# A Fourier-feature attention phase in pairs of 1024-wide tiles with 32-row angle strips

## What was changed

The features phase is written anew. The other phases stay as they are, and so does the arithmetic of rounding, fraction, absolute value, sine and cosine.

- Angles: two tiles form a pair, 1024 columns wide in one PSUM buffer, so a block has 16 pairs. Each angle product uses only the 32 rows of its head group (K and Q rows of a strip against the same rows of a projection table of 128 x 512 instead of 128 x 2048); the two products of a pair use neighbouring strips.
- ScalarE, VectorE: every operation on a pair has 1024 columns. The rounding of even pairs stays on ScalarE, that of odd pairs goes to VectorE.
- Contractions: both sides are issued for two pairs at once, with the four column groups innermost. The products of keys and values are turned back with two 128 x 128 transposes in place of eight, and ScalarE copies only the blocks that belong to a head, into a tile that was zeroed once.
- Norms: the stream's norm and the attention's input norm come from one variance, with the second root argument scaled by (1 + 1e-5) and a matching offset. Roots are computed on a 128 x 12 tile for both norms of the next block and the norm of the tail of the block before, and spread over the tokens by a product of the constant matrix with a diagonal tile.
- Order: the blocks are unrolled. During block i the slots between its pairs hold the norm and the projections of block i+1 and the tail of block i-1. The last query contraction of a block is issued in the first slot of the next. All of x is loaded once, and the output has two buffers.

```diff
+PAIRS = 16
...
+        PB, PBF = sb("proj_blocks", [P, BLK]), sb("proj_scaled", [P, BLK])
+        IDENT, MEAN = sb("ident", [P, P]), sb("mean_sel", [P, P])
+        HALFPI = sb("half_pi", [P, 1])
+        X = sb("x", [P, NBLK, BLK])
+        X2N, YN = sb("x_normed", [P, BLK]), sb("y_normed", [P, BLK])
+        Y = [sb(f"y{k}", [P, BLK]) for k in range(2)]
+        QT, KT = ([sb(f"{x}_t{k}", [P, BLK]) for k in range(2)] for x in ("q", "k"))
+        VP = sb("v_padded", [P, 2, 4, 4, 4, 32])
+        NR, RR, RA = (sb(x, [P, 2, 2 * BLK]) for x in ("rounded", "fraction", "fraction_abs"))
+        FT = sb("features", [P, 2, 4, 2, BLK])
+        KVS = sb("kv_t", [P, 2, 2 * P])
+        KVP = sb("kv", [P, 2, 2, 4, P])
+        AT = sb("attn_t", [P, BLK])
+        H = sb("hidden", [P, 4, BLK])
+        ZC, ZQ, ZCT, ZQT = (sb(x, [P, BLK]) for x in ("centered", "centered_sq", "centered_tail", "centered_sq_tail"))
+        DG = sb("rstd_diag", [P, 3, 4, P])
+        ARG, YR, RT, RN = (sb(x, [P, 12]) for x in ("rsqrt_arg", "rsqrt_val", "rsqrt_tmp", "rnorm"))
+
+        def ps(name, w=BLK):
+            return ctx.enter_context(nc.psum_tensor("f_ps_" + name, [P, w], F32))
+        TB = [ps("angle0", 2 * BLK), ps("angle1", 2 * BLK)]
+        KV, AB, G, NB = ps("kv"), ps("attn"), ps("tail"), ps("norm")
...
+            def norm_rows(b, k):
+
+                pe.wait_ge(diag, 3 * b + k + 1)
+                if k == 0:
+                    pe.wait_ge(n_arg, 2 * b + 2)
+                else:
+                    pe.wait_ge(n_out, 2 * b + 1)
+                mm(NB[:], MEAN[:], DG[:, k].rearrange("p c k -> p (c k)"), start=True, stop=True).then_inc(n_bc, 1)
...
+            def angles(U):
+
+                i, u = U // PAIRS, U % PAIRS
+                after(pe, frac, U - 1)
+                if u == 0:
+                    pe.wait_ge(proj_out, 2 * i + 2)
+                for x in range(2):
+                    r = 2 * (u % 2) + x
+                    rows, out = slice(32 * r, 32 * r + 32), TB[U % 2][:, x * BLK:(x + 1) * BLK]
+                    if u < 8:
+                        c = u // 2
+                        last = mm(out, KT[i % 2][rows, c * P:(c + 1) * P], PBF[rows, :], start=True, stop=True)
+                    else:
+                        j = u // 2 - 4
+                        last = mm(out, PBF[rows, j * P:(j + 1) * P], QT[i % 2][rows, :], start=True, stop=True)
+                last.then_inc(angle, 1)
+
+            def use_k(i, c):
+
+                R = 8 * i + c
+                pe.wait_ge(feats, 4 * R + 4)
+                if c == 0:
+                    pe.wait_ge(vpad, 4 * i + 4)
+                    after(pe, kvs_out, 2 * i)
+                if c == 2:
+                    pe.wait_ge(kvs_out, 2 * i + 1)
+                s = c // 2
+                for j in range(4):
+                    for g in range(4):
+                        last = mm(KV[32 * g:32 * g + 32, 2 * P * s:2 * P * s + 2 * P], VP[:, i % 2, c, j, g, :], FT[:, R % 2, g, :, j * P:(j + 1) * P],
+                                  start=(c == 0 and j == 0), stop=True, skip_group_check=True)
+                last.then_inc(used, 1)
...
+            def use_q(i, j):
+
+                R = 8 * i + 4 + j
+                pe.wait_ge(feats, 4 * R + 4)
+                if j == 0:
+                    pe.wait_ge(kvp_out, 4 * i + 4)
+                for s in range(2):
+                    for r in range(2):
+                        for g in range(4):
+                            last = mm(AB[32 * g:32 * g + 32, s * N:(s + 1) * N], KVP[:, s, r, j, 32 * g:32 * g + 32],
+                                      FT[:, R % 2, g, r, s * N:(s + 1) * N], start=(j == 0 and s == 0 and r == 0), stop=True,
+                                      skip_group_check=True)
+                last.then_inc(used, 1)
+
+            def back(i, s):
+
+                pe.wait_ge(kvs_out, 2 * i + s + 1)
+                if s == 0:
+                    after(pe, at_out, i)
+                else:
+                    pe.wait_ge(kvp_out, 4 * i + 2)
+                for r in range(2):
+                    last = nc.tensor.transpose(AB[:, (2 * s + r) * P:(2 * s + r + 1) * P], KVS[:, s, r * P:(r + 1) * P], IDENT[:])
+                last.then_inc(kvt, 1)
...
+                    if U + 2 < PAIRS * NBLK:
+                        angles(U + 2)
+                    if u == 0 and i > 0:
+                        use_q(q, 3)
+                    elif u in (2, 4, 6, 8):
+                        use_k(i, u // 2 - 1)
+                    elif u in (10, 12, 14):
+                        use_q(i, u // 2 - 5)
+                    if u == 5:
+                        back(i, 0)
+                    if u == 9:
+                        back(i, 1)
+                    if nxt:
+                        if u == 0:
+                            norm_mean(i + 1)
+                        if u == 3:
+                            norm_var(i + 1)
+                        if u == 7:
+                            norm_rows(i + 1, 0)
+                        if u == 8:
+                            norm_rows(i + 1, 1)
+                        if u == 10:
+                            project_q(i + 1)
+                        if u == 11:
+                            project_k(i + 1)
+                        if u == 12:
+                            project_v(i + 1)
+                    if i > 0:
+                        if u == 1:
+                            tail_wo(q)
+                        if u == 3:
+                            tail_mean(q)
+                        if u == 5:
+                            tail_var(q)
+                        if u == 7:
+                            tail_rows(q)
+                        if 9 <= u < 13:
+                            tail_hidden(q, u - 9)
+                        if u == 14:
+                            tail_out(q)
...
+            def round_pair(U):
+
+                act.wait_ge(angle, U + 1)
+                after(act, frac, U - 1)
+                a(NR[:, U % 2, :], TB[U % 2][:], ACT.Copy, bias=ROUND).then_inc(rounded_act, 1)
+
+            def sines(U):
+
+                R, h = U // 2, U % 2
+                after(act, used, R - 1)
+                act.wait_ge(frac, U + 1)
+                a(FT[:, R % 2, 2 * h:2 * h + 2, 1, :], RR[:, U % 2, :].rearrange("p (x k) -> p x k", x=2), ACT.Sin, scale=-TWO_PI).then_inc(feats, 1)
...
+            def kv_scaled(i, s):
+                act.wait_ge(used, 8 * i + 2 * s + 2)
+                after(act, kvt, 2 * (i - 1) + s + 1)
+                a(KVS[:, s, :], KV[:, 2 * P * s:2 * P * s + 2 * P], ACT.Copy, scale=1.0 / RM).then_inc(kvs_out, 1)
+
+            def kv_out(i, s):
+                act.wait_ge(kvt, 2 * i + s + 1)
+                after(act, used, 8 * i)
+                for r in range(2):
+                    o = (2 * s + r) * P
+                    a(diag_of(KVP[:, s, r].rearrange("p j k -> p (j k)")), AB[:, o:o + P].rearrange("p (g j d) -> p j g d", g=4, j=4),
+                      ACT.Copy).then_inc(kvp_out, 1)
...
+                    if u % 2 == 1 and U + 1 < PAIRS * NBLK:
+                        round_pair(U + 1)
+                    sines(U)
...
+            def round_pair(U):
+
+                dve.wait_ge(angle, U + 1)
+                ts(NR[:, U % 2, :], TB[U % 2][:], ROUND, None, ALU.add).then_inc(rounded_dve, 1)
+
+            def fraction(U):
+
+                dve.wait_ge(rounded_dve if U % 2 else rounded_act, U // 2 + 1)
+                after(dve, feats, 2 * U - 2)
+                stt(RR[:, U % 2, :], NR[:, U % 2, :], ROUND, TB[U % 2][:], ALU.subtract, ALU.subtract).then_inc(frac, 1)
+                dve.wait_ge(frac, U + 1)
+                ts(RA[:, U % 2, :].bitcast(I32), RR[:, U % 2, :].bitcast(I32), 0x7FFFFFFF, None, ALU.bitwise_and).then_inc(fabs, 1)
+
+            def norm_center(b):
+
+                dve.wait_ge(n_mean, b + 1)
+                tt(ZC[:], X[:, b, :], NB[:], ALU.subtract).then_inc(n_cent, 1)
+
+            def norm_args(b):
+
+                dve.wait_ge(n_var, b + 1)
+                v = NB[:, 0:8].rearrange("p (c u) -> p c u", u=2)[:, :, 0]
+                ts(ARG[:, 0:4], v, 1.0 / (D * D), 1e-5 / (D * D), ALU.mult, ALU.add).then_inc(n_arg, 1)
+                ts(ARG[:, 4:8], v, (1.0 + 1e-5) / (D * D), 1e-10 / (D * D), ALU.mult, ALU.add).then_inc(n_arg, 1)
+
+            def tail_args(q):
+
+                dve.wait_ge(t_var, q + 1)
+                ts(ARG[:, 8:12], G[:, 0:8].rearrange("p (c u) -> p c u", u=2)[:, :, 0], 1.0 / (D * D), 1e-5 / (D * D), ALU.mult, ALU.add).then_inc(t_arg, 1)
+
+            def newton(n, b, q):
+
+                if b is not None:
+                    dve.wait_ge(n_arg, 2 * b + 2)
+                if q is not None:
+                    dve.wait_ge(t_arg, q + 1)
+                yi = YR[:].bitcast(I32)
+                for k in range(CHAIN):
+                    if k > 0:
+                        dve.wait_ge(chain, n * (CHAIN - 1) + k)
+                    if k == 0:
```

(92 more changed lines are left out.)

534 lines of the change are left out of this document (246 added, 288 removed).

## What the kernel has to compute

```python
def _L0_attn_ref(x, proj_mat, wq, bq, ...):
    # x (16, 256, 128); D_MODEL = 128, N_HEAD = 16, D_HEAD = 8, D_KMAP = 128
    def _fourier_kernel(x, proj_mat):
        p = jnp.einsum('blhd,dm->blhm', x, proj_mat) / math.sqrt(D_HEAD)
        return jnp.concatenate([jnp.cos(p), jnp.sin(p)], axis=-1) / math.sqrt(D_KMAP)
    x2 = _layer_norm(x, ln1_g, ln1_b)
    q = (x2 @ wq + bq).reshape(B, L, N_HEAD, D_HEAD)
    k = (x2 @ wk + bk).reshape(B, L, N_HEAD, D_HEAD)
    v = (x2 @ wv + bv).reshape(B, L, N_HEAD, D_HEAD)
    qp = _fourier_kernel(q, proj_mat)
    kp = _fourier_kernel(k, proj_mat)
    kv = jnp.einsum('blhm,blhd->bhmd', kp, v)
    attn = jnp.einsum('blhm,bhmd->blhd', qp, kv)
    attn = attn.reshape(B, L, D_MODEL) @ wo + bo
    x = x + attn
    x2 = _layer_norm(x, ln2_g, ln2_b)
    h = jax.nn.relu(x2 @ w1 + b1)
    x = x + (h @ w2 + b2)
    return x
```

```python
x = L0_attn_x
xn = _layernorm(x, axis=-1)
x = x + _L0_attn_ref(xn, ...) + _L0_ffn_ref(xn, ...)
xn = _layernorm(x, axis=-1)
x = x + _L1_attn_ref(xn, ...) + _L1_ffn_ref(xn, ...)
return x
```

## The kernel as it stood

| | us |
|---|---|
| time, median of 3 runs | 5128.53 (5125.22 to 5132.47) |
| the profiled execution: its own time | 5129.49 |
| the profiled execution: span in the profile | 5127.7 |

### Profiler output for the unedited kernel

One profiled execution on the slowest core, in us unless ns is written; L12 is line 12 of the kernel. 1 busy time (PEld: TensorE's weight loads), 2 busy tenths in 40 slices (PEclk: granted clock), 3 DMA queues, 4 the chain that ended last, 5 costly groups with the idle time before them and its releaser, 6 DMA issues. The chain is left out here.

```text
span 5127.7 us, 120607 instructions
## 1 busy us (share of the span) xinstructions
PE 4725.2 (92%) x45392; PEld 3555.8 (69%) x45392; DVE 3840.9 (75%) x6774; ACT 3167.3 (62%) x5142; POOL 1796.5 (35%) x966
## 2 busy tenths in 40 slices
PE   6888887699999999999999999999999999869999
PEld 2333332588877887778877888777877787648788
DVE  5665664788888888888888888888888888656554
ACT  4666655467666666667766766676766676523333
POOL 0000000555544555555545555455545555200000
PEclk9999999899999999999999999999999999979999
DMA  0000000222212222222222222222222222110000
GB/s 24 7 6 6 12 4 5 81 62 57 55 48 79 56 59 57 68 60 56 58 53 78 56 56 59 69 61 55 57 54 78 55 56 55 40 44 9 8 6 4
DMA packets 133931, 232.27 MB, mean 45 GB/s; under 512 B 29208, under 2 KB 33952, under 8 KB 132128
## 3 DMA queue, kind: packets, MB, share of 16 engines
q1 hardware_dynamic: 133408, 225.16, 16.8%
HBM read 32.11 MB, written 4.19 MB: 7 GB/s over the span
## 5 line engine op out<-in xcount | busy, mean ns | idle before, releaser
L660 POOL TENSOR_TENSOR qk_rotated<-qk_rotated,rotary_sines 128x1024 f32<-128x1024 f32 x384 | 914.1, 2381 | 1391.5 <-DVE rotary_sines L748 1391.5
L671 POOL TENSOR_TENSOR qk_rotated<-qk_rotated,rnorm 128x1024 f32<-128x1024 f32 x384 | 747.4, 1947 | 314.9 <-DVE rnorm L814 307.5
L756 DVE TENSOR_REDUCE qk_sumsq<-qk_squared 128x16 f32<-128x1024 f32 x384 | 467.5, 1217 | 299.9 <-ACT qk_squared L502 299.8
L221 PE MATMUL ps_proj<-qkv_w_hi,x_shifted_hi 128*128 128x512 f32 x1152 | 492.5, 427 | 47.5 <-DVE qkv_w_lo L716 24.1
L509 ACT ACTIVATE q_t<-ps_qk_t 128x512 f32<-128x512 f32 x384 | 229.4, 597 | 459.3 <-PE ps_qk_t L277 459.3
L738 DVE TENSOR_TENSOR qk_rotated<-ps_proj,rotary_scaled 128x1024 f32<-128x1024 f32 x384 | 466.8, 1216 | 4.4 <-ACT qk_squared L502 4.4
L748 DVE TENSOR_TENSOR rotary_sines<-ps_proj,rotary_scaled 128x1024 f32<-128x1024 f32 x384 | 466.6, 1215 | 0.2 <-POOL qk_rotated L660 0.2
L523 ACT ACTIVATE k_t_by_head<-ps_qk_t 64x512 f32<-64x512 f32 x768 | 451.8, 588 | 12.2 <-PE ps_qk_t L286 2.9
L222 PE MATMUL ps_proj<-qkv_w_lo,x_shifted_hi 128*128 128x512 f32 x1152 | 457.0, 397 | 0.0
L223 PE MATMUL ps_proj<-qkv_w_hi,x_shifted_lo 128*128 128x512 f32 x1152 | 457.0, 397 | 0.0
L502 ACT ACTIVATE qk_squared<-ps_proj 128x1024 f32<-128x1024 f32 x384 | 392.2, 1021 | 70.6 <-DVE qk_sumsq L756 52.6
(11 more groups left out here) (239 smaller groups left out, 10680.6 us busy)
## 6 DMA issues: line engine op xcount, KB each, us to landing
v_by_window<-v_tokens SPq DMA_DIRECT2D x1152, 128.0 KB, 2.4
v_by_window<-v_tokens SPq DMA_DIRECT2D x384, 64.0 KB, 2.1
v_by_window<-v_by_window SPq DMA_DIRECT2D x192, 64.0 KB, 2.0
qkv_w_raw<-in_layer_qk_dram SPq DMA_DIRECT2D x7, 1664.0 KB, 7.8
layer_w<-in_layer_w_dram SPq DMA_DIRECT2D x6, 580.5 KB, 3.9
layer_w<-in_layer_w_dram SPq DMA_DIRECT2D x6, 512.0 KB, 3.5
f_x<-in_x_dram SPq DMA_DIRECT2D x8, 256.0 KB, 2.8
f_x_tail<-in_x_dram SPq DMA_DIRECT2D x8, 256.0 KB, 3.3
```

The source lines that it names most:

```text
L221: mm(out, hi, HI[:, o:o + 512], start=True, stop=False)
L660: tt(u, u, TB[:], ALU.add).then_inc(added, 1)
L671: tt(u, u, r.unsqueeze(3).broadcast_to((P, 2, 8, DH)), ALU.mult).then_inc(scaled, 1)
L756: nc.vector.reduce_sum(SS[:, 16 * i:16 * i + 16], SQ[:].rearrange("p (h e) -> p h e", e=DH), AX).then_inc(sumsq, 1)
```

## Timing with the edit

New time over old: 0.9382, so faster.

| | before | after |
|---|---|---|
| time, median of 4 runs each | 5126.88 us | 4809.40 us |
| ratio, with its 95% interval | | 0.9382 (0.9365 to 0.9398) |
| span of the profiled execution | 5127.7 us | 4814.0 us |

The kernel is 317 us faster. The forecast was 4793 us with a range of 4730 to 4890.

A forecast was written before the change was run, and what follows sets the result against it. TensorE was taken to bound the features phase; eight blocks of 65 us plus about 45 us for start and drain make 565 us instead of 900, saving 335 us: 4793 us, range 4730 to 4890.

The forecast's parts named there:

- the engine that sets the pace: Features phase: TensorE with its waits, busy 88 of 100 us, sets about 107 us for each of eight blocks.
- TensorE's work in a block: Features phase: of the 98 us of TensorE work in a block, about 58 are left after the change.
- The query contraction: Query side of features phase: the key side's pattern of four column groups in turn removes 162 of 244.4 us.
- The angle strips: Angle products, 277 us: pairs using 32 rows each on different row groups overlap, which removes 138 us.
- The forecast's side case for strips that don't overlap: Angle products: if 32-row strips don't overlap, TensorE has 75 us a block and the time is about 4890 us.
- The other engines: VectorE and ScalarE in features phase: about 51 us a block on either; three engines mesh imperfectly, so 65 us a block.
- The 1024-wide operations: Operations on a pair of tiles in features phase: estimated at 2.6 us on ScalarE and 2.5 us on VectorE.
- Start and drain: Ends of the features phase: about 45 us on top of the eight blocks.
- The way to end slower: Features phase: pairs stop overlapping, 7.9 us a pair instead of 6.7, about 5280 us; chance of slower 0.03.

## Review

### Why the prediction was right, and where its steps missed

**The main cause.** The forecast named TensorE as the engine that sets the pace of the features phase and its work as what the change removes. That was right, and it is the main cause of the 317 us. From the first block's end to the eighth's the time fell from 726.4 to 428.3 us, by 298 us. TensorE's busy time fell by 248 us of that, from 634.3 to 386.1. Its time without work fell by 50 us, from 92 to 42. With the query contraction's column group put outermost again, seven blocks got 76 us of TensorE work and 76 us of length back. With that and full-row angle products TensorE was busy for 95% of the blocks, with 109 us of its 248 back. The other 139 us were put back by no run. By the traces most of them come from issuing products together: the query contraction's for four tiles at once (85 us), the key contraction's likewise (17 us), the angle products in pairs (27 us).

**TensorE's work in a block.** The forecast went from 98 to 58 us a block, and 55.2 were measured. The nearness is partly luck. The 98 us fit the sum over TensorE's groups of instructions before the change (786.5 us in eight blocks), whose times overlap each other. The engine itself was busy for 744.0 us in the phase, and for 90.6 us a block over the seven blocks. At the other end the fallen clock is in the 55.2 us. The kernel with full-row products, at the full clock, had 60.1 us a block. Less 0.75 us for each of 16 pairs, that makes an estimate of 48 us for the changed kernel at the full clock. So a start that was too high and a clock that was left out went against each other.

**The query contraction.** The forecast took 162 us off it, from 244.4 to 82 us, by the duration of the key contraction, and put all of it down to the order over the column groups. It measured 72.2 us. Four products over four column groups in turn overlap: sixteen took 1.93 us, where four in one group had taken 1.91 us. By the Trainium skill, page "TensorEngine Tiling (Array Packing)", section Key Properties, different tiles can load weights and multiply in parallel; these two durations agree with it. But the order is only about half of the gain. Sixteen products issued together with the column group outermost took 4.59 us, not 4 x 1.91 = 7.6 us, so the rest came with issuing four tiles at once. That is why the old order put back cost 80 us of time and not about 150.

**The angle strips.** The forecast took 138 us off the angle products, by an overlap that it said the trace of before did not show. They went from 276.8 to 149.6 us, and a pair of strips took 1.13 us against 1.88 us for a pair over 128 rows. Yet this step was mis-sized in what it is worth. With full-row products the kernel took 4834.32 us and its phase ended only 24 us later. The forecast's side case for strips that don't overlap said 4890 us, with 75 us of TensorE work a block. The kernel with full-row products has 60.1. Three reasons show. First, back-to-back pairs and contractions issued sixteen at a time had already made TensorE's work smaller than a count of single products said. Second, the clock: with full-row products it was 1.00 in seven blocks, with strips 0.88, and the key contraction, untouched by that edit, took 61.9 us in one and 74.3 us in the other over the whole phase. Of the 84 us that the strips save in seven blocks at the full clock, 34 are left in TensorE's busy time. Third, TensorE waits more: it is without work for 24 us with full rows and for 42 us with strips, so that of the 34 us 16 are left in the length.

**The clock.** The forecast said nothing of it and priced TensorE at the full clock throughout. In the changed kernel it fell to 0.50, the lower of its two levels (1.2 GHz of 2.4), in most blocks once for about 10 us and once for about 3 us. One such fall is below. Each row is a window with the busy us of PE, PEld, DVE, ACT and POOL, then the granted clock.

```profile
220.00:230.00 10.00, 9.53 (x87) 3.72 (x84) 9.83 (x12) 7.31 (x9) 0.00 (x0) 1.00 0.07 26
236.00:238.00 2.00, 1.34 (x12) 1.25 (x14) 1.46 (x2) 2.00 (x3) 0.00 (x0) 1.00 0.00 0
238.00:240.00 2.00, 2.00 (x24) 0.78 (x26) 1.69 (x9) 2.00 (x5) 0.00 (x0) 0.90 0.00 0
240.00:242.00 2.00, 1.81 (x20) 0.51 (x12) 1.85 (x6) 1.69 (x2) 0.00 (x0) 0.50 0.00 0
242.00:244.00 2.00, 0.70 (x2) 0.51 (x4) 1.94 (x3) 0.66 (x1) 0.00 (x0) 0.50 0.00 0
244.00:246.00 2.00, 2.00 (x5) 0.50 (x2) 2.00 (x4) 1.44 (x2) 0.00 (x0) 0.50 0.00 0
246.00:248.00 2.00, 2.00 (x3) 0.67 (x2) 1.97 (x3) 1.00 (x2) 0.00 (x0) 0.50 0.00 0
248.00:250.00 2.00, 2.00 (x6) 0.50 (x4) 1.11 (x3) 1.10 (x2) 0.00 (x0) 0.54 0.00 0
250.00:260.00 10.00, 9.24 (x83) 3.73 (x80) 8.51 (x9) 7.54 (x11) 0.00 (x0) 1.00 0.01 2
```

TensorE was without work for 0.66 us shortly before the fall, and stayed at half speed for some 10 us, in which ScalarE lost time too. In the same stretch of the program the kernel with full-row products waited for 1.66 us at a time, at 1.00:

```profile
254.00:256.00 2.00, 1.57 (x32) 0.66 (x22) 1.85 (x6) 1.63 (x2) 0.00 (x0) 1.00 0.00 0
256.00:258.00 2.00, 0.76 (x2) 0.49 (x3) 1.97 (x3) 0.72 (x1) 0.00 (x0) 1.00 0.00 0
```

Nor does the busy share tell where the clock falls: before the change 87% busy went with 1.00 and after it 90% with 0.88. What goes with the fall is the strips. Of the changed kernel and its variants the four with strips had 0.81 to 0.91 and the two with full rows 1.00, and the angle products are all that differs within two pairs of them (0.88 against 1.00, and 0.91 against 1.00 with the old order of the query contraction). By the Trainium skill, page "TensorE: Matmul & The Clock Gate", section "HAM oscillation — how this bites in real kernels", waits between bursts of matrix work let the clock fall again and again. Among the kernels with strips the trace agrees: the lowest clock, 0.81, is that of the kernel in which TensorE waits longest, up to 18.2 us. But waits alone don't tell strips from full rows: TensorE waited up to 1.93 us at a time in the kernel before, and the clock stayed at 1.00. What it is in the strips that lets the clock fall, and why TensorE's waits in the kernel before, longer in sum, did not, stays open.

**The other engines.** The forecast put VectorE and ScalarE at about 51 us a block and TensorE at 58, and 65 us for the block because three near-equal engines don't mesh. Measured were 48.4, 46.9 and 55.2 us, and a block of 61.2, with only 6 us beyond TensorE's. The forecast gave no price to the small roots by themselves. In the kernel before, running the root chain on 12 columns alone, with the roots of the other 500 left out, saved 78 us, mostly by taking TensorE's time without work from 92 to 40 us in seven blocks. In the changed kernel the whole drop of that time is as large; that the small roots make it there too is likely and not shown. Widening the chain there to 1536 columns cost about 150 us (ratio 0.9675 against 0.9382), since the chain stands in one piece in VectorE's queue and holds up the fraction that TensorE waits for, once for 18.2 us. The 1024-wide operations, on which the forecast spent a paragraph, are worth little: with each of them cut into two of 512 columns the kernel took 4805.58 us, as much as the changed one, with the features phase 15 us longer and the rest 25 us shorter.

**Start and drain, and the rest.** The sum of 565 us for the phase met the measured 561.3 us, but by two errors against each other. Eight blocks took 490 us where 520 had been forecast, and start and drain 72 us where 45 had been. The 16 us by which the time missed come from the phases behind it: the untouched rest of the span was 24 us longer, in an execution 6 us slower than the median. With the old kernel's loop written out that rest was 10 us longer, within the 13 us by which executions of one kernel differ. The kernel with operations of 512 columns, also written out, had 4228.1 us, as before. The cause of this loss was not found.

**The way to end slower**, that pairs stop overlapping at 7.9 us each, didn't come about: a pair took 61.2 / 16 = 3.8 us.

### What to carry to other kernels

Find the engine that is busy for nine tenths of a block, and price a change by what it does to that engine's busy time: here 76 us of its work put back cost 76 us. Issue products on different column groups many at a time and in turn: sixteen took 1.93 us so, 4.59 us with the column group outermost, and 7.6 us tile by tile. What other engines save is worth at most the time in which this engine waits for them, but a long chain in one piece in their queues comes back in full. When TensorE's products are made narrower, look at the granted clock: strips that saved 84 us of multiplication in seven blocks shortened them by 16 us.

### What the runs showed of the hardware

- Two products on neighbouring 32-row strips that write the two halves of a 1024-wide PSUM buffer overlap: 1.13 us for a pair of 512 columns, against 1.88 us for a pair over 128 rows.
- With strips TensorE's clock fell to 0.50 for stretches of up to some 10 us although the engine was busy for 90% of the time. With full rows it stayed at 1.00, at 94.5% busy and, in the kernel before, at 87%.
- Sixteen products with four in a row on one column group took 4.59 us. That is more than in turn over the groups (1.93 us) and less than four times the 1.91 us of four products that stand alone between other work.
- The untouched phases took between 4228.1 and 4252.7 us in the profiled executions of nine kernels that differ only in what stands ahead of them.
